# Quantising four of fourteen feed-forward units on GpSimd, summing VectorE's steps in PSUM, and one bank for both gate products

**Trace summary.** The page is one execution under the profiler, slowest core; times in us unless marked ns, Lnnn a source line. Parts: engine busy times, 40 slices in busy tenths (PEclk is TensorE's granted clock), DMA queues, the critical chain, the costliest instruction groups (busy, mean ns, idle before and its releaser), DMA issues. The chain is left out here.

```text
span 1337.3 us, 12176 instructions
## 1 busy us (share of the span) xinstructions
PE 1154.6 (86%) x3736; PEld 497.9 (37%) x3736; DVE 1115.0 (83%) x1284; ACT 796.6 (60%) x991; POOL 582.7 (44%) x454
## 2 busy tenths in 40 slices
PE   6869888888668798898889988889988989998998
PEld 3423333332233343343334332333333333346443
DVE  6877888887699999999867798999999999994311
ACT  1047888888698878898512567566655665551100
POOL 0265566664200000000000188998999997980000
PEclk9958999999888999998899999999999999997999
DMA  7000000000001000011000600100161020110000
GB/s 274 1 1 1 2 2 2 1 2 2 16 0 32 26 22 13 0 56 22 1 18 0 254 8 9 41 9 16 52 216 40 16 102 8 39 45 1 9 24 32
DMA packets 30993, 47.26 MB, mean 35 GB/s; under 512 B 8369, under 2 KB 16817, under 8 KB 30673
## 3 DMA queue, kind: packets, MB, share of 16 engines
q1 hardware_dynamic: 30928, 46.47, 10.2%
HBM read 44.10 MB, written 2.23 MB: 35 GB/s over the span
## 5 line engine op out<-in xcount | busy, mean ns | idle before, releaser
L1087 POOL TENSOR_TENSOR arena<-arena 128x1024 f32<-128x1024 f32 x128 | 300.2, 2359 | 44.2 <-DVE arena L864 43.2
L864 DVE TENSOR_TENSOR_SCAN arena<-psum,arena 128x1024 f32<-128x1024 f32 x128 | 290.2, 2278 | 2.4 <-POOL arena L1074 2.4
L1621 PE MATMUL psum<-arena 128*128 128x512 f32 x512 | 253.6, 610 | 16.5 <-POOL arena L1087 15.9
L1309 ACT ACTIVATE psum<-arena 128x512 f32<-128x512 f32 (+1 forms) x256 | 166.3, 682 | 155.1 <-DVE arena L864 154.2
L1175 ACT ACTIVATE arena<-arena 128x1024 f32<-128x1024 f32 (+2 forms) x210 | 224.0, 1107 | 50.3 <-DVE arena L708 37.5
L708 DVE SCALAR_TENSOR_TENSOR arena<-arena 128x1024 f32<-128x1024 f32 (+2 forms) x182 | 207.2, 1190 | 0.0
L639 DVE TENSOR_REDUCE arena<-psum 128x1 f32<-128x512 f32 x256 | 169.8, 685 | 41.5 <-PE psum L1417 39.1
L1531 PE MATMUL psum<-arena 128*128 128x512 f32 (+1 forms) x352 | 166.4, 634 | 15.9 <-ACT arena L1210 15.9
L980 POOL TENSOR_TENSOR arena<-arena 128x4 f32<-128x4 f32 x8 | 8.7, 1086 | 377.3 <-DVE arena L532 377.3
L1621 PEld LDWEIGHTS psum<-arena 128*128 128x128 f32 x512 | 95.6, 194 | 158.5 <-issue 107.2
L1126 ACT ACTIVATE arena<-psum 128x1024 f32<-128x1024 f32 x128 | 126.1, 1022 | 39.1 <-PE psum L1435 39.0
(11 more groups left out here) (151 smaller groups left out, 1549.6 us busy)
## 6 DMA issues: line engine op xcount, KB each, us to landing
arena<-rows SPq DMA_DIRECT2D x32, 512.0 KB, 7.5
arena<-w SPq DMA_DIRECT2D x20, 256.0 KB, 3.0
arena<-w_in SPq DMA_DIRECT2D x16, 256.0 KB, 2.8
arena<-w_out SPq DMA_DIRECT2D x4, 1024.0 KB, 5.6
arena<-w SPq DMA_DIRECT2D x1, 2752.0 KB, 18.3
arena<-x SPq DMA_DIRECT2D x2, 1024.0 KB, 9.0
arena<-arena SPq DMA_DIRECT2D x128, 1.0 KB, 1.7
arena<-w_in SPq DMA_DIRECT2D x1, 2048.0 KB, 8.4
```

The source lines that it names most:

```text
L864: V.tensor_tensor_scan(HF_[:, q % HN, :], bank(2 + 2 * (q % 2), 2), db.rearrange("p n t -> p (n t)"), 0.0, ALU.mult, ALU.add).then_inc(sca ...
L1087: G_.tensor_tensor(G[q % GN], HF_[:, q % HN, :], CR[:, 2 * p:2 * p + 2, :].rearrange("p n t -> p (n t)"), ALU.mult)\
L1309: A.activation(psum[:, at_ + h:at_ + S], D[k % 2][:, h:S], ACT.Exp, scale=AC[:, NS * (k % DC) + n:NS * (k % DC) + n + 1]).then_inc(da_done, 1)
L1621: mm = T.matmul(bank(YS), ident, G[q % GN][:, h * S:h * S + S], start=False, stop=(p == PER - 1 and h == 1))
```

**Old kernel.**

| | before |
|---|---|
| median of 3 runs | 1342.33 us (1336.53 to 1342.41) |
| profiled execution | 1339.05 us, span 1337.3 us |
| granted TensorE clock, mean | 0.943 |
| busy: TensorE, VectorE, ScalarE, GpSimd | 1154.6, 1115.0, 796.6, 582.7 us |
| first gate product of the stage starts | 373.3 us |
| last output part (L1516) starts | 688.6 us |

**Task.**

```python
def nf4_quant_dequant(w):
    flat = w.reshape(-1, BLOCKSIZE)                  # 64
    absmax = jnp.max(jnp.abs(flat), axis=1, keepdims=True)
    normalized = flat / jnp.where(absmax == 0, 1.0, absmax)
    bounds = (NF4_CODE[:-1] + NF4_CODE[1:]) * 0.5    # 15 bounds
    idx = jnp.searchsorted(bounds, normalized)
    return (NF4_CODE[idx] * absmax).reshape(shape)
...
gate = jnp.einsum('bsd,hd->bsh', x, dq1)             # x: 2 x 512 x 512
up = jnp.einsum('bsd,hd->bsh', x, dq2)
h = jax.nn.silu(gate) * up
return jnp.einsum('bsh,dh->bsd', h, dq3)
```

**Patch.** GpSimd quantises the units (W12, 3), (W12, 6), (W12, 9) and (W3, 4) by itself, with 15 compare-and-multiply instructions and 14 additions for each. VectorE's other ten units, 150 steps, run one unit after the other instead of two interleaved, and every step is two halves that add to PSUM banks 6 and 7 (512 numbers each) instead of SBUF. As these banks held output parts and layernorm turns, output parts now go to bank 5, and to banks 2 to 5 for the later ranges; both gate products share bank 2, the up products have banks 3 and 4. The plan's order is worked out anew, with 1.8 us for a step and 54 us for a unit of GpSimd.

```diff
+POOL_UNITS = [(W12, 3), (W12, 6), (W12, 9), (W3, 4)]
+DVE_UNITS = [u for u in LATE if u not in POOL_UNITS]
+ORDER = [(unit, i) for unit in DVE_UNITS for i in range(EDGES_N)]
+STEPS_N = len(ORDER)
+RING = 4
+STEP_US, POOL_US = 1.8, 54.0
+def schedule():
+    finish, free = {(W12, 0): -1}, 8.0
+    for unit in LATE:
+        m, k = unit
+        if unit in LAST:
+            finish[unit] = LAST[unit]
+            continue
+        if m == W12 and k >= RING:
+            free = max(free, (finish[W12, k - RING] + 6) * STEP_US)
+        free += POOL_US
+        before = finish[LATE[LATE.index(unit) - 1]]
+        finish[unit] = max(before + 1, math.ceil(free / STEP_US))
+    return finish
...
+        def sum_half(unit, w):
+            m, k = unit
+            if m == W12:
+                return bank(6 + w)[0:ht_rows(k)].unsqueeze(1)
+            n = sum(ht_rows(p) for p in PAIRS[k])
+            return bank(6 + w)[:, 0:2 * n].rearrange("p (g h) -> p g h", g=2)
...
             def edge(t):
...
+                for w in range(2):
+                    acc, src = sum_half(unit, w), half_of(mark, w)
+                    if t:
+                        dve.wait_ge(edge_done, 2 * t - 1 + w)
+                    if i:
+                        V.scalar_tensor_tensor(acc, src, step, acc, ALU.mult, ALU.add).then_inc(edge_done, 1)
+                    else:
...
+                        V.tensor_scalar(acc, src, step, STEP_SUM, ALU.mult, ALU.add).then_inc(edge_done, 1)
...
+            def quantise(n):
...
+                def level(i):
+                    op, step = (ALU.is_le, -float(STEPS[i])) if i < 7 else (ALU.is_gt, float(STEPS[i]))
+                    own.step(G_.tensor_scalar(acc if i == 0 else term[i % 2], src, float(EDGES[i]), step, op, ALU.mult))
+                own.wait()
+                level(0)
+                for i in range(1, EDGES_N):
+                    own.wait()
+                    level(i)
+                    if i > 1:
+                        own.step(G_.tensor_tensor(acc, acc, term[(i - 1) % 2], ALU.add))
+                own.wait()
+                G_.tensor_tensor(src, acc, term[(EDGES_N - 1) % 2], ALU.add).then_inc(unit_done, 1)
...
             def silu(h, b):
-                act.wait_ge(gu_ps, 2 * h + b + 1)
+                act.wait_ge(gate_ps, 2 * h + b + 1)
...
-                A.activation(SG[0:n, b * S:b * S + S], bank(2 + b)[0:n], ACT.Silu).then_inc(silu_done, 1)
+                A.activation(SG[0:n, b * S:b * S + S], bank(2)[0:n], ACT.Silu).then_inc(silu_done, 1)
...
                 for b in range(NB):
-                    if h:
-                        pe.wait_ge(ht_done, 2 * (h - 1) + b + 1)
-                    for w in range(2):
+                    if h or b:
+                        pe.wait_ge(silu_done, 2 * h + b)
+                    for w, done in ((0, gate_ps), (1, up_ps)):
+                        if w and h:
+                            pe.wait_ge(ht_done, 2 * (h - 1) + b + 1)
                         for c in range(EC):
-                            mm = T.matmul(bank(2 + 2 * w + b)[0:n], DQT[:, h % 2, w, c, 0:n], XNT[:, c, b * S:b * S + S],
+                            mm = T.matmul(bank((2, 3 + b)[w])[0:n], DQT[:, h % 2, w, c, 0:n], XNT[:, c, b * S:b * S + S],
                                           start=(c == 0), stop=(c == EC - 1))
-                    mm.then_inc(gu_ps, 1)
+                        mm.then_inc(done, 1)
```

More of the change, by code:

```diff
@@ L47 @@
 EARLY_STEPS = EDGES_N * len(EARLY)
[L48 to L62, removed]
+POOL_UNITS = [(W12, 3), (W12, 6), (W12, 9), (W3, 4)]
+DVE_UNITS = [u for u in LATE if u not in POOL_UNITS]
+ORDER = [(unit, i) for unit in DVE_UNITS for i in range(EDGES_N)]
+STEPS_N = len(ORDER)
+FIRST = {unit: t for t, (unit, i) in enumerate(ORDER) if i == 0}
+LAST = {unit: t for t, (unit, i) in enumerate(ORDER) if i == EDGES_N - 1}
+RING = 4
[13 more added lines that the diff above has]
+    return finish
+FINISH = schedule()
+PREPARE = {h: FINISH[W12, h - RING] + 4 for h in range(RING, NH)}
 W3_EARLY_AFTER = {0: (0, 1), 1: (2, 3)}
@@ L66, with output @@
 NR = len(Y_RANGES)
-Y_BEHIND = {(W12, 5): [(0, 0), (0, 1)], (W12, 6): [(0, 2)], (W12, 7): [(0, 3), (0, 4)], (W12, 8): [(0, 5)],
-            (W12, 9): [(0, 6)], (W12, 10): [(0, 7)]}
+Y_BEHIND = {(W12, h): [(0, h - 4)] for h in range(4, 11)}
 Y_BEHIND.update({(W3, k): [(k - 1, i) for i in range(NT)] for k in range(2, len(PAIRS))})
+Y_AFTER = {(W12, 10): [(0, 7)]}
+Y_BANKS = (2, 3, 4, 5)
 def plan():
-    step, turn, copies, gate_up, part = 1.55, 2.8, 3.5, 7.8, 0.97
+    turn, copies, product, part = 2.8, 3.5, 3.7, 0.97
     at_, pe = {}, 0.0
-    after = lambda us: math.ceil(us / step)
+    after = lambda us: math.ceil(us / STEP_US)
+    def output(rng, i):
+        nonlocal pe
+        pe += part * (Y_RANGES[rng][1] - Y_RANGES[rng][0])
+        at_["out", rng, i] = after(pe) + 2
     for unit in [(W12, 0)] + LATE:
         m, k = unit
-        pe = max(pe, (LAST.get(unit, -2) + 2) * step) + turn
-        at_["copy", unit] = after(pe) + 2
+        pe = max(pe, (FINISH[unit] + 1.5) * STEP_US) + turn
+        at_["copy", unit] = after(pe) + 1
         turned = pe
         for rng, i in Y_BEHIND.get(unit, ()):
-            pe += part * (Y_RANGES[rng][1] - Y_RANGES[rng][0])
-            at_["out", rng, i] = after(pe) + 2
+            output(rng, i)
         if m == W12:
@@ L87, in plan @@
             for b in range(NB):
-                pe += gate_up
-                at_["gate", k, b] = after(pe) + 2
-                at_["hidden", k, b] = after(pe) + 3
+                pe += product
+                at_["gate", k, b] = after(pe) + 1
+                pe += product
+                at_["hidden", k, b] = after(pe) + 2
             if k in W3_EARLY_AFTER:
-                at_["copy_early", k] = after(pe) + 3
+                at_["copy_early", k] = after(pe) + 2
+        for rng, i in Y_AFTER.get(unit, ()):
+            output(rng, i)
     return at_
@@ L258, in build @@
         MARK = at(o, NMARK * 2 * E).rearrange("p (k n) -> p k n", k=NMARK); o += NMARK * 2 * E
-        NACC = at(o, 2 * 2 * E).rearrange("p (k n) -> p k n", k=2); o += 4 * E
+        LEVEL = at(o, 2 * 2 * E).rearrange("p (k n) -> p k n", k=2); o += 4 * E
         DQ = at(o, 2 * 2 * E).rearrange("p (k w e) -> p k w e", k=2, w=2); o += 4 * E
@@ L269, in build @@
         W3G = at(41000, 4 * HF).rearrange("p (g h) -> p g h", g=4)
-        RING = 4
         WR = at(46504, RING * 2 * E).rearrange("p (k w e) -> p k w e", k=RING, w=2)
@@ L341, in build @@
             sem(n) for n in ("am_done", "w3_v", "e_term", "e_add", "w3_dq", "w3_tr", "w3_ev", "mark_done"))
-        edge_done = [sem("edge_done_a"), sem("edge_done_b")]
-        nf_v, dq_done, dq_tr, dq_ev, gu_ps, silu_done, ht_done, y_ps, x_ffn = (
-            sem(n) for n in ("nf_v", "dq_done", "dq_tr", "dq_ev", "gu_ps", "silu_done", "ht_done", "y_ps", "x_ffn"))
+        edge_done, unit_done = sem("edge_done"), sem("unit_done")
+        nf_v, dq_done, dq_tr, dq_ev, gate_ps, up_ps, silu_done, ht_done, y_ps, x_ffn = (
+            sem(n) for n in ("nf_v", "dq_done", "dq_tr", "dq_ev", "gate_ps", "up_ps", "silu_done", "ht_done", "y_ps", "x_ffn"))
         u_ps, conv_done, u_done, g_ps, gs_done, ssm_ps, ss_ev, sq_done, ms_ps, rr_done, pn_done = (
@@ L405, in half_of, with ln_bank @@
             return a[:, n * w:n * w + n]
+        def sum_half(unit, w):
[4 more added lines that the diff above has]
+            return bank(6 + w)[:, 0:2 * n].rearrange("p (g h) -> p g h", g=2)
+        def ln_bank(k, i):
+            return bank((4 if k == 1 else 6) + i % 2)
+        y_bank = lambda n: Y_BANKS[n % 4] if n >= NT else 5
         STEP_SUM = float(np.float32(float(NF4[0]) + float(STEPS.astype(np.float64).sum()) / 2))
@@ L613, in prepare, with scaled @@
                 V.reciprocal(am[:, 3, :], am[:, 2, :]).then_inc(am_done, 1)
+            def scaled(h):
+                n = ht_rows(h)
+                b3 = WR[0:n, h % RING].rearrange("p w (b k) -> p (w b) k", k=BLK)
+                dve.wait_ge(am_done, h + 1)
+                V.tensor_tensor(b3, b3, AM[0:n, h % RING, 3].unsqueeze(2).broadcast_to([n, 2 * E // BLK, BLK]), ALU.mult)\
+                 .then_inc(nf_v, 1)
             def first_tile():
@@ L679, in _ @@
                             prepare(t)
+                    if n == NG and t:
+                        scaled(t)
             dve.wait_ge(et_tr, NG)
             dve.wait_ge(pv_done, NG * TS_)
[L685 to L691, removed]
@@ L693, in edge @@
             def edge(t):
-                u, i = ORDER[t]
-                unit, k, done = LATE[u], TURN[t], edge_done[u % 2]
-                mark, acc = like(MARK[:, t % NMARK], unit), like(NACC[:, u % 2], unit)
+                unit, i = ORDER[t]
+                mark = like(MARK[:, t % NMARK], unit)
+                step = float(STEPS[i]) / 2
                 dve.wait_ge(mark_done, t + 1)
[L699 to L709, removed]
```

(102 more changed lines are left out.)

**Forecast.** VectorE and TensorE shared the feed-forward bound; VectorE would shrink some 40 us, leaving TensorE the bound. Starting near 393 us with some 250 to 285 us of work, it likely ends at 665, 25 us won: 1319 us, 1302 to 1337.

**Outcome.** The edit cost 7.4% of the run time.

| | before | after |
|---|---|---|
| median | 1342.37 us (4 runs, 1336.53 to 1342.91) | 1438.82 us (4 runs, 1437.95 to 1444.06) |
| ratio to before | | 1.0737, 95% interval 1.0698 to 1.0776 |
| profiled execution, span | 1339.05 us, 1337.3 us | 1437.95 us, 1436.2 us |
| granted TensorE clock, mean | 0.943 | 0.907 |
| last output part of the stage starts | 688.6 us | 787.9 us |

The change made the kernel 96 us slower. The last output part (L1516 before, L1598 after) starts 99 us later, so all of the loss lies in the feed-forward stage.

A forecast was written before the change was run, and what follows sets the result against it.

The forecast's parts named there:

- 15 compares of at most that: GpSimd's unit in the feed-forward stage: 15 compares, each at most an addition's 2.35 us, so 33 to 68 us a unit.
- the forecast end near 665 us: End of TensorE's work in the feed-forward stage: between 643 and 678 us, likely 665, where it ended at 690 before.
- The bad case: GpSimd's compares cost as much as additions: the 25 us won are spent, about 1360 us; slower in any way 0.09.
- The rest of the sum: Feed-forward stage: VectorE's steps fall from 230 to about 190 us, and TensorE, the new bound, ends 25 us earlier.
- A half step on PSUM: VectorE's step as two halves on PSUM: 1.50 us a step at worst, about 1.35 estimated, in place of 1.19.
- The forecast for TensorE: From the second unit on: units 191 us, output parts 86, last turns about 8; 285 us, some 250 at full clock.
- the second unit's turn: TensorE's work from the second feed-forward unit on was to start near 393 us instead of 400.
- The other way in which it could end slower: Shared gate bank, with SiLU in ScalarE's fixed order, delays TensorE 2 us or more at each of 22 products; about 1360 us.

**Why the prediction was wrong.**

The prediction was 1319 us, faster; the kernel took 1438.82 us, 7.4% slower.

**The main cause is the length of GpSimd's unit.** One unit took some 90 us (the fourth from 635.5 to 725.6 us) where the new plan allows 54, because a compare-and-multiply on 128x1024 numbers took 3.67 us and an addition 2.39: 15 x 3.67 + 14 x 2.39 = 88.5 us, and small gaps. GpSimd ran the four units back to back from 362.8 to 725.6 us, so the last was ready 37 us after the start of the last output part in the kernel before (688.6 us). VectorE stood 130 us waiting for them. With only nine compares a unit, which made it about 53 us long, and nothing else changed, the kernel took 1315.18 us: 124 us less than with the change, and 27 us less than before.

**The step that failed: "15 compares of at most that", an addition's 2.35 us.** The prediction put GpSimd's unit at 14 additions and 15 compares, 33 to 68 us, and took the plan's 54. No row of the trace before had a compare on GpSimd. I took the two-input addition as a ceiling for a one-input instruction, and leaned on the plan's 54 us, which no row bore out. The compare is 1.5 times the addition, not at most equal. With the multiplication by the step left out of it, it took 2.82 us, still above the addition, so the ceiling fails even for one operation. The range of 33 to 68 us for a unit should have been open upwards, and the estimate should have asked at what length four units outlast the stage: for the forecast end near 665 us, with the last two output ranges (14.0 and 7.1 us) and their turns behind it, GpSimd had to be done near 640 us, which leaves 277 us from 363 us on, 69 a unit, hardly above the top of that range. This is an estimate from the output ranges' durations in the changed kernel.

The Trainium skill, "GPSIMD Engine Reference", section "4.1 Engine selection", says, in a row on additions, multiplications and maxima, that two-input elementwise work on GpSimd is about twice as slow as on VectorE, and one-input work roughly at line rate. The first agrees with this case: 2.39 us against the 1.22 us of a VectorE product of two inputs of 128x1024 numbers in the kernel before. The second does not hold for a compare: a one-input instruction took 2.82 us with one operation and 3.67 with two, against 0.69 us for VectorE's tensor_scalar of the same size in the kernel before. The measurement decides.

**The bad case stopped too early.** The prediction named dear compares as a way to lose, but only as dear as additions, 68 us a unit, at 1360 us. They were dearer. With units of 77 us (one operation a compare) the kernel took 1384.04 us in one run, with units of 91 us 1438.82 us, so units of 68 us would have given some 1350 us; this estimate carries that difference on in a straight line. By it the limit failed and not the price.

A late unit also holds up work that has no need of it. VectorE's order is fixed, so behind the scaling that waits for GpSimd stand products of gate and up and output additions that need nothing of that unit; TensorE stood 28.2 us behind one such addition, and 62 us passed from GpSimd's last instruction to the start of the last output part. Of these, the last unit's own turn and the two output ranges behind it take only 24 us (764.4 to 788.5 us). So with four units of this length another order could save some 36 us by this estimate, and the stage would still end some 60 us later than before; no such order was tried.

**The rest of the sum held.** A half step on PSUM took 0.69 us for 512 numbers and followed its neighbour about every 0.60 us (twelve in 7.26), 1.2 us a step; the estimate was 1.35. With all 14 units on VectorE, sums in PSUM and the one gate bank in place, the kernel took 1348.43 us, ratio to before 1.0023 (0.9999 to 1.0046), so together they are no cost that can be measured here. The forecast for TensorE, a last output part ending near 665 us if GpSimd is in time, is what the kernel with nine compares shows: the part starts at 665.3 us, and its 1315 us are close to the forecast 1319. The agreement is a little better than the terms: the second unit's turn began at 397.7 us there, hardly earlier than before (399.7 us) and not near 393. This part of the mechanism was right; it rested on a length of GpSimd's unit that fifteen compares do not give.

**The other way in which it could end slower did not happen.** As both gate products share one bank, TensorE was to wait for SiLU 2 us or more at each of 22 products. With 14 units on VectorE, its products waited for SiLU three times, 4.5 us in all with the weight loads; the 32.3 us of such a wait in the changed kernel fall in a stretch in which VectorE waits for GpSimd and ScalarE's signs wait for VectorE.

How many units GpSimd can carry follows the same figure: with two, at a plan of 93 us, the kernel took 1335.75 us, ratio to before 0.9940 (0.9917 to 0.9963); with none 1348.43; with four 1438.82.

**What to carry to other kernels.**

Before work goes to an idle engine, find a row for each of its instructions on that engine; where there is none, price it by a range that is open upwards, and work out at which duration the engine becomes the one that ends last. A constant in a static plan is a claim about the chip: here VectorE's order was laid out for 54 us, a unit took 90, and VectorE's wait spread to engines whose work was ready. Sums in PSUM and one bank for two products, taken together, were free here; moving units off VectorE paid only where GpSimd finished them in time.

**What the runs showed of the hardware that was not expected.**

A GpSimd compare with a constant, 128x1024 float32, with a multiplication in the same instruction took 3.63 us at the least, alike with VectorE busy or idle; without the multiplication it took 2.77 us at the least. An addition of two inputs took 2.39.

GpSimd's work also lengthens some instructions of VectorE. The layernorm scaling (L577, one input of 512 float32 in SBUF) between 359 and 376 us, first in the changed kernel, where GpSimd compares beside it, then in the kernel with two units on GpSimd, which begin at 402.7 us (groups by line):

```profile
L577 DVE TENSOR_SCALAR arena<-arena 128x512 f32<-128x512 f32 x8 | 7.9, 1019 | 1.3 <-PE psum L1451 1.2
```

```profile
L577 DVE TENSOR_SCALAR arena<-arena 128x512 f32<-128x512 f32 x8 | 4.3, 545 | 2.1 <-PE psum L1451 1.8
```

It took 1.02 us beside GpSimd's compares and 0.55 without them, 3.6 us for all eight. The half steps with a PSUM operand showed nothing of the kind: from 420 to 600 us they took 0.69 us beside GpSimd's work and 0.70 with no unit on GpSimd. The Trainium skill, "SBUF — State Buffer", section "🔬 SBUF: two separate sides", says that VectorE and GpSimd share a pair of SBUF ports, held by one of them for a whole instruction, when VectorE runs in a two-port mode, or reads two SBUF inputs while GpSimd's instruction reads SBUF. The longer scaling fits that, if it is in such a mode, which no run here shows. With two SBUF inputs the traces are mixed. The scalings of GpSimd's three w1 and w2 units, each begun as the next compares began (454.6, 545.3 and 635.5 us), took 2.13 us a pair, where a pair took 1.29 at 361.2 us, before any compare. Four others (L769) took 0.68 us each beside the changed kernel's compares, as without them, but 1.22 each beside compares of one operation. It is a small part of the 96 us, and no run took it apart further.
